# Last attention: exps at the head of ScalarE's step, and queries and keys projected and read in two halves

**Profiler page.** The page is one execution under the profiler, slowest core; times in us unless marked ns, Lnnn a source line. Parts: engine busy times, 40 slices in busy tenths (PEclk is TensorE's granted clock), DMA queues, the critical chain, the costliest instruction groups (busy, mean ns, idle before and its releaser), DMA issues. The chain is left out here.

```text
span 2669.4 us, 41674 instructions
## 1 busy us (share of the span) xinstructions
PE 2340.3 (88%) x12420; PEld 1535.0 (58%) x12420; DVE 1607.7 (60%) x5264; ACT 1295.2 (49%) x3755; POOL 1267.8 (47%) x1301
## 2 busy tenths in 40 slices
PE   5999999996999999999999599992688898699992
PEld 4888888883455555555555456551344444566661
DVE  5767667666766766766775533335756764643334
ACT  4444444444656656656666344432266575343332
POOL 2444444440555555555555168870534320038883
PEclk9999999997999999999999589995789999699996
DMA  5000000011000000000000735553000000515554
GB/s 175 1 16 16 16 16 16 16 52 44 1 1 1 1 1 1 1 1 1 1 1 1 258 67 86 86 81 92 0 1 1 1 1 1 208 39 86 86 86 122
DMA packets 72819, 112.30 MB, mean 42 GB/s; under 512 B 11505, under 2 KB 59633, under 8 KB 72241
## 3 DMA queue, kind: packets, MB, share of 16 engines
q0 software_dynamic: 30336, 42.73, 9.7%
q1 hardware_dynamic: 42304, 67.38, 7.3%
HBM read 80.72 MB, written 36.32 MB: 44 GB/s over the span
## 5 line engine op out<-in xcount | busy, mean ns | idle before, releaser
L1220 POOL TENSOR_TENSOR b_sm<-b_sm,b_rden 128x128 f32<-128x128 f32 (+3 forms) x512 | 355.3, 721 | 356.4 <-DVE b_rden L1173 356.3
L1113 ACT ACTIVATE b_sm<-b_sm,b_mn 128x128 f32<-128x128 f32 (+3 forms) x512 | 284.9, 568 | 22.7 <-DVE b_mn L1165 21.6
L1104 ACT ACTIVATE b_pt<-b_t 128x128 f32<-128x128 f32 (+3 forms) x512 | 195.7, 439 | 143.1 <-PE b_t L1042 142.9
L1165 DVE CUSTOM_DVE_ANT_0 b_sm<-b_f,maskB 128x128 f32<-128x128 f32 (+3 forms) x512 | 233.6, 489 | 2.3 <-issue 1.2
L1032 PE MATMUL b_f<-b_k,b_q 64*128 64x128 f32 (+3 forms) x1024 | 209.3, 485 | 29.0 <-DVE b_prod L1154 15.0
L1154 DVE SCALAR_TENSOR_TENSOR b_prod<-b_f,b_sin 32x512 f32<-32x512 f32 x320 | 219.8, 687 | 4.3
L2319 DVE TENSOR_REDUCE c_nm<-c_first 128x2 f32<-128x1024 f32 x128 | 155.5, 1221 | 89.6 <-PE c_first L2053 89.4
L1590 POOL DMA_INDIRECT XN<-rows,m_slots x158 | 156.9, 993 | 94.1 <-issue 47.2
L536 POOL TENSOR_TENSOR a_q<-a_prod 128x512 f32<-128x512 f32 x64 | 81.7, 1277 | 238.7 <-DVE a_prod L424 237.9
L1042 PE MATMUL b_t<-ident,b_sm 128*128 128x128 f32 x1280 | 193.7, 282 | 1.0 <-ACT b_pt L1104 0.8
L1042 PEld LDWEIGHTS b_t<-ident,b_sm 128*128 128x128 f32 x1280 | 142.6, 141 | 87.6 <-issue 60.1
(11 more groups left out here) (327 smaller groups left out, 5253.0 us busy)
## 6 DMA issues: line engine op xcount, KB each, us to landing
WM<-in_m_w_dram SPq DMA_DIRECT2D x4, 3072.0 KB, 17.1
WM<-in_m_w_dram SPq DMA_DIRECT2D x4, 2432.0 KB, 14.4
acc<-in_zeros_dram SPq DMA_DIRECT2D x3, 2176.0 KB, 14.6
n_part<-acc SPq DMA_DIRECT2D x12, 512.0 KB, 7.8
a_wa<-in_a_wa_dram SPq DMA_DIRECT2D x8, 512.0 KB, 4.4
b_w<-in_b_w_dram SPq DMA_DIRECT2D x1, 3072.0 KB, 11.0
XN<-rows,m_slots POOLq DMA_INDIRECT x158, 2.8
X<-in_x_dram SPq DMA_DIRECT2D x4, 512.0 KB, 5.7
```

The lines of the kernel that those rows point to most:

```text
L1104: act.activation(pt[:, M % 2, head, 0:t + 1, t * P:(t + 1) * P], back_bank(("t", S, head))[:, 0:keys(t)].rearrange("p (k n) -> p k n", n=P ...
L1113: act.activation(sm[:, s, 0:keys(t)], sm[:, s, 0:keys(t)], ACT.Exp, scale=-1.0, bias=mn[:, s:s + 1], accum_out=den[:, s:s + 1]).then_inc(s ...
L1165: dve.tensor_tensor_reduce(sm[:, s, 0:keys(t)], front_bank(("s", S, head))[:, 0:keys(t)], mask[:, SEQ - keys(t):SEQ], 1.0, -3 * NEG, ALU.a ...
L1220: pool.tensor_tensor(sm[:, s, 0:keys(t)], sm[:, s, 0:keys(t)], rden[:, s:s + 1].to_broadcast([P, keys(t)]), ALU.mult).then_inc(s_pn, 1)
```

**Old kernel.**

| | before |
|---|---|
| median of 3 runs | 2670.75 us (2668.85 to 2671.43) |
| profiled execution | 2671.59 us, span 2669.4 us |
| busy share of the span | TensorE 88%, VectorE 60%, ScalarE 49%, GpSimd 47% |
| TensorE busy and granted clock, 2000 to 2100 us | 89.59 of 100 us, 0.95 |
| TensorE busy and granted clock, 2100 to 2200 us | 89.93 of 100 us, 0.98 |
| VectorE's maxima (L2319), 1911 to 2270 us | 128, 155.5 us busy, 89.4 us idle before them for the scores |
| projection of 512 columns, four matmuls at 2007.78 | 1.98 us, the next TensorE work starts at 2009.69 |
| projection of 256 columns, four matmuls at 2038.51 | 1.13 us, the next TensorE work starts at 2039.57 |
| read of 512 columns (L2256), of 256 columns (L2263) | 0.69 us, 0.42 us |

**Reference program.**

```python
q = (layernorm(x, ln_q_g, ln_q_b) @ Wq + bq).reshape(b, c, HEAD, HD).transpose(0, 2, 1, 3)
kv = (layernorm(x, ln_kv_g, ln_kv_b) @ Wkv + bkv).reshape(b, c, 2, HEAD, HD)
k = kv[:, :, 0].transpose(0, 2, 1, 3)
v = kv[:, :, 1].transpose(0, 2, 1, 3)
q = apply_rotary(q * scale, x)
k = apply_rotary(k * scale, x)
qn = layernorm(q, ln_h_g, ln_h_b)
kn = layernorm(k, ln_h_g, ln_h_b)
logits = jnp.einsum('bhqd,bhkd->bhqk', qn, kn) / jnp.sqrt(jnp.float32(HD))
att = jax.nn.softmax(logits, axis=-1)
a = jnp.einsum('bhqk,bhkd->bhqd', att, v)
return a.transpose(0, 2, 1, 3).reshape(b, c, d) @ Wo + bo
```

**Patch.** ScalarE's exps come first in its step, ahead of the copy of the maxima and the copy of the queries that are turned again. The projection of a tile's queries and keys, one block of 512 columns that VectorE reads in one instruction, becomes two blocks of 256 columns on two steps (0 and 1, 3 and 4, ...), each read by an instruction of its own; the products that follow stay on their steps and wait for both.

```diff
--- before.py
+++ after.py
@@ -1933,8 +1933,9 @@
             pairs.append(("first", turned_first(s)))
         if tile_at(s, KEYS_AT, 2) is not None:
             pairs.append(("keys", tile_at(s, KEYS_AT, 2)))
-        if tile_at(s, PROJ_AT, 3) is not None:
-            singles.append(("qk", tile_at(s, PROJ_AT, 3)))
+        for j in range(2):
+            if tile_at(s, PROJ_AT + j, 3) is not None:
+                singles.append(("qk"[j], tile_at(s, PROJ_AT + j, 3)))
         if tile_at(s, V_AT, 1) is not None:
             singles.append(("v", tile_at(s, V_AT, 1)))
         if group_at(s, O_AT) is not None:
@@ -2011,15 +2012,16 @@
                     if at == 0:
                         return
                     kind, n = singles[at - 1]
-                    pe.wait_ge({"qk": s_bq, "v": s_bv, "o": s_at, "a": s_af, "out": s_ye}[kind], n + 1)
+                    done = 2 * n + 1 if kind == "q" else 2 * n + 2 if kind == "k" else n + 1
+                    pe.wait_ge({"q": s_bq, "k": s_bq, "v": s_bv, "o": s_at, "a": s_af, "out": s_ye}[kind], done)
 
                 def project(kind, n):
                     single_free((kind, n))
-                    cols = slice(0, W2) if kind == "qk" else slice(W2, 3 * DIM)
+                    first = {"q": 0, "k": DIM, "v": 2 * DIM}[kind]
                     for k in range(KD):
-                        x = pe.matmul(p_x[:, 0:cols.stop - cols.start], c.HT[:, k, n * P:(n + 1) * P], w[:, k, cols],
+                        x = pe.matmul(p_x[:, 0:DIM], c.HT[:, k, n * P:(n + 1) * P], w[:, k, first:first + DIM],
                                       start=(k == 0), stop=(k == KD - 1))
-                    x.then_inc(s_pqk if kind == "qk" else s_pv0, 1)
+                    x.then_inc(s_pv0 if kind == "v" else s_pqk, 1)
 
                 def turn_keys(n):
                     pe.wait_ge(s_hi, n + 1)
@@ -2133,8 +2135,9 @@
                         turn_q("first", grp, s_trq)
                     if tile_at(s, KEYS_AT, 2) is not None:
                         turn_keys(tile_at(s, KEYS_AT, 2))
-                    if tile_at(s, PROJ_AT, 3) is not None:
-                        project("qk", tile_at(s, PROJ_AT, 3))
+                    for j in range(2):
+                        if tile_at(s, PROJ_AT + j, 3) is not None:
+                            project("qk"[j], tile_at(s, PROJ_AT + j, 3))
                     if tile_at(s, V_AT, 1) is not None:
                         project("v", tile_at(s, V_AT, 1))
                     if group_at(s, O_AT) is not None:
@@ -2214,12 +2217,12 @@
                 act.wait_ge(s_z, 1)
                 for s in range(FIRST_STEP, LAST_STEP):
                     b, i = s // PER_BATCH + 1, s % PER_BATCH
+                    if 0 <= s - SECOND < NP:
+                        exps(s - SECOND)
                     if s % GROUP == 0 and 0 <= s // GROUP - 1 < GROUPS_ALL:
                         max_high(s // GROUP - 1)
                     if turned_again(s) is not None:
                         copy_q("again", turned_again(s), s_tr2, s_q2)
-                    if 0 <= s - SECOND < NP:
-                        exps(s - SECOND)
                     if turned_first(s) is not None:
                         copy_q("first", turned_first(s), s_trq, s_qe)
                     if tile_at(s, KEYS_AT, 2) is not None:
@@ -2248,12 +2251,13 @@
                         x = dve.scalar_tensor_tensor(dst[:, :, :], src[:, :, :], f, norm, ALU.mult, ALU.mult)
                     x.then_inc(s_tab, 1)
 
-                def read_qk(n):
-                    dve.wait_ge(s_pqk, n + 1)
+                def read_qk(n, j):
+                    dve.wait_ge(s_pqk, 2 * n + j + 1)
                     if n >= TB:
                         dve.wait_ge(s_lo, n - TB + 1)
                         dve.wait_ge(s_lq, TB)
-                    dve.tensor_tensor(qk[:, n % TB, :], p_x[:, :], bias[:, 0:W2], ALU.add).then_inc(s_bq, 1)
+                    own = slice(j * DIM, (j + 1) * DIM)
+                    dve.tensor_tensor(qk[:, n % TB, own], p_x[:, 0:DIM], bias[:, own], ALU.add).then_inc(s_bq, 1)
 
                 def read_v(n):
                     b, t = n // TB, n % TB
@@ -2266,7 +2270,7 @@
                 def cos_products(n):
                     t = n % TB
                     dve.wait_ge(s_tab, n // TB + 1)
-                    dve.wait_ge(s_bq, n + 1)
+                    dve.wait_ge(s_bq, 2 * n + 2)
                     dve.wait_ge(s_r, n)
                     if n // TB >= 3:
                         dve.wait_ge(s_y, (n // TB - 2) * 2)
@@ -2369,8 +2373,9 @@
                         copy_o(group_at(s, GROUP - 1 + SECOND + LAG))
                     if i == 0 and b < BATCH:
                         tables_of(b)
-                    if tile_at(s, PROJ_AT, 3) is not None:
-                        read_qk(tile_at(s, PROJ_AT, 3))
+                    for j in range(2):
+                        if tile_at(s, PROJ_AT + j, 3) is not None:
+                            read_qk(tile_at(s, PROJ_AT + j, 3), j)
                     if tile_at(s, 1, 3) is not None:
                         cos_products(tile_at(s, 1, 3))
                     if tile_at(s, 4, 3) is not None:
@@ -2398,7 +2403,7 @@
                 def sin_products(n):
                     t = n % TB
                     pool.wait_ge(s_tab, n // TB + 1)
-                    pool.wait_ge(s_bq, n + 1)
+                    pool.wait_ge(s_bq, 2 * n + 2)
                     pool.wait_ge(s_r, n)
                     if n // TB >= 3:
                         pool.wait_ge(s_y, (n // TB - 2) * 2)
```

**Predicted.** TensorE, busy about nine tenths of the last attention, was taken to set the pace, losing mostly to waits for exps. Terms -13 + 5 + 3 + 1 - 1 = -5 us gave 2665 us, range 2655 to 2675.

**After the run.** The edit hardly moved the run time (+0.33%).

The changed kernel takes 2679.16 us in the median (2674.52 to 2681.12) where the kernel before, run beside it, takes 2669.14 us. The ratio is 1.0033 with a 95% interval of 1.0026 to 1.0040, which at 2670 us is 8.8 us more (6.9 to 10.7).

What follows compares the result with a forecast made beforehand.

Steps and rivals of the forecast that it cites:

- 13 us won in the waits of the transposed scores for the exps: Last attention: exps first removes 13 of TensorE's 21.9 us of waits, on every eighth step and on steps turning queries again.
- 5 us lost in the last batch: Last batch, 32 steps: the copy of the turned queries waits for later scores' exps, 1.2 us, four times.
- 1 us for the first batch's projections: First batch, projections with nothing beside them: the halves can't overlap, so another 1 us is lost.
- 1 us won: Shared tile: the shorter block spares some exps a wait, perhaps 1 us.
- The term of TensorE's extra time: Split projection: about 0.2 us more of TensorE for each of 16 tiles, 3 us, some hidden.
- VectorE's second step at 4.1 us: Second step of three: read, products and two sums behind the maximum take about 4.1 us on VectorE.
- The rival of the prediction: Projecting steps: VectorE sets the pace, removed stalls become waits for maxima, about 2679 us; slower had chance 0.18.

**Why the prediction was wrong.**

**The exps at the head of ScalarE's step: right in direction and near in the net, though both terms were too large.** I took 13 us won in the waits of the transposed scores for the exps, and 5 us lost in the last batch, 8 us net. With this order alone the kernel took 2663.74 us against 2671.18, 6.1 us less by the ratio of 0.9977 (2.9 to 9.1). In its trace TensorE's waits for exps fall by 6.9 us (21.9 to 15.0), about half of the 13. Where the kernel before and this one both ran at full clock, twelve projecting steps took 31.04 us for 32.30 and twenty others 52.82 for 54.61; three times both, an estimate for the 96 steps, is 9.2 us. The last 31 steps of scores lengthen by 2.58 us (61.49 to 64.07) for the forecast 5. There each of the four turns does delay the next maximum by 1.17 us (three times 2.82 or 2.83 us for 1.66, once 4.95 for 3.78), 4.7 us together; against it, steps 96 to 99 take 4.17 us for 6.22, which I had not set off. Some 9 won and 2.6 lost stand for 13 and 5, and that the net comes so near the forecast 8 is in part luck.

**The split of the projection: wrong, and this is the step that failed.** I gave it 3 us of TensorE's time, 1 us for the first batch's projections and 1 us won, 3 us together. With the split alone, without the new order of the exps, the kernel took 2685.95 us, ratio 1.0065, 17.4 us slower. This is the main cause of the measured 1.0033: beside the exps' 6 us of gain the split loses about 15 us (1.0033 against 0.9977), for the forecast 3.

**The term of TensorE's extra time did not show.** With both halves projected into one bank on two steps, one read of both, and the products one step later, the kernel took 2663.12 us (0.9971), no more than with the projection whole (0.9977).

**What costs instead is twofold, and the prediction had neither with its size.** The first is a chain. The halves share one tile, so TensorE may project the keys only when VectorE has read the queries, and VectorE reads them at their place in its step, behind a maximum of 1.2 us. I wrote that the halves can't overlap, but counted 1 us for it in the first batch and nothing elsewhere. With this chain in place and the products moved out of the way the kernel took ratio 1.0013; without it, 0.9971: 11.2 us. In the traces of these two kernels it is 5.0 us ahead of the first scores and 4.6 us in the first 96 steps (252.11 for 247.55 us). It shows as waits of TensorE before a projection (1.79 us where it projects a tile's keys at the low clock, 1.47 us at full clock). The first maximum comes 51.2 to 53.5 us after the first projection in the five traced kernels with the chain, and 44.9 to 48.9 us in the five without. The granted clock of TensorE in the first 22 us of the projections is 0.50 to 0.55 in the five with it, nearly the lower level of 1.2 GHz throughout, and 0.66 to 0.85 in the others. In the chained kernels each block there is followed by 0.5 us or more of waiting for a read; in the trace after, a half takes 2.08 us at the low clock and 1.13 at the high. So part of what the chain costs there is a low clock; that the waits are what kept it low fits all ten traces but wasn't tested by itself.

**The second is the place of the products.** The second read moved to the step of the products, which VectorE and GpSimd then start at the same moment. Before, VectorE had a maximum in between, and GpSimd began during it. Run together, VectorE's pair of products takes 1.30 us, where it took 1.13 in the kernel before and 0.75 with GpSimd's elsewhere; GpSimd's take 0.98 and 0.92 us for 0.74. I priced VectorE's second step at 4.1 us by durations of a kernel in which they met less, and as a rival only. The Trainium skill, page "SBUF — State Buffer", section "Who interferes with whom", says that a VectorE instruction with two SBUF inputs contends with a GpSimd instruction that reads SBUF; both kinds of product have two SBUF inputs, and the trace agrees with the slowing. The same section of the Trainium skill calls the port pair that the two engines share an exclusive lock. Here the four products, 0.75 and 1.48 us when apart, were done within 1.9 us of the first one's start, less than their sum of 2.23 us, so in part they overlapped, and the measurement decides. Moving the products one step later in the changed kernel brought 5.3 us (1.0033 to 1.0013), holding GpSimd's behind VectorE's 4.8 us (to 1.0015); with one read, where no chain hides it, the place costs 12.8 us (1.0019 against 0.9971). Even the unsplit projection loses 5.6 us when it is put on the products' step (0.9998 against 0.9977).

**The clock carries much of both, and the prediction had no term for it.** In the first twelve projecting steps, where over half of those steps' loss falls (31.17 us for 25.84), TensorE was busy for 22.0 us instead of 17.3 with the same columns, at a granted clock of 0.73 for 0.93. With nothing split and the projection on the products' step these twelve steps took 33.91 us at 0.75, against 25.85 us at 0.92 with the projection in its old place. At full clock in both, the same move cost only 1.5 us in twelve steps (32.55 for 31.05). Over the timed executions the granted clock of the whole span has a median of 0.936 to 0.937 for the kernel before, 0.933 for the changed one, 0.931 with the split alone and 0.940 with both faults out. An estimate from these: the share not granted is 168 to 171 us of 2669 before and some 180 us of 2679 after, 9 to 11 us more, the size of the 8.8 us measured; it is an upper bound for what the clock took, as TensorE also waits within it. The edits are what changed between these kernels, so the split stays the cause. How far it costs through its waits and how far through the lower clock was not separated.

**The rival of the prediction had the right time, 2679 us, for half of the reason.** It held that VectorE's second step of three would set the pace of the projecting steps. These did become slower (101.28 us for 92.08 in 36 steps), in part by the clock. But it took the exps' gain for lost, and that gain is there in the other steps (157.10 for 166.70 us, with some help of a higher clock in steps 44 to 64), and it did not have the chain. That its figure agrees with the measured one to a microsecond is chance.

**What stays open.** The two faults overlap: mended singly they bring 4 to 5 us each, together 16.5 us (the overlap of 7.5 us is known to about 5 us either way). How the overlap comes about (most likely a stall of VectorE for the keys hides a slower pair of products, and the other way about) was not measured. The gap of 4 us to the first scores between the kernel before (48.90 us) and the one with the exps' order alone (44.92 us) is not the order's, since no exps run there: the projections ran at 0.66 of the clock in one execution and at 0.85 in the other.

**What to carry to other kernels.**

Before splitting a block that goes through a single buffer, ask where in the reader's program order the first half is read: the second half starts only there, and a free-running producer becomes one in lock step with its consumer. Ask too which instructions now become ready at the same moment on VectorE and GpSimd, since two products that read SBUF slow each other, and a maximum that stood between them was worth keeping. And when two faults sit on one path, mending either shows little: the pair has to be tried together.

**What the runs showed of the hardware.**

- A pair of VectorE products of 128x256 from SBUF takes 0.75 us with GpSimd's products elsewhere and 1.30 us together with them; GpSimd's go from 0.74 to 0.98 and 0.92 us. Reductions of PSUM on VectorE (1.21 to 1.23 us) did not slow GpSimd's products, which took 0.74 us beside them.
- In the 30 us ahead of the first projection TensorE was busy for some 8 us, at a granted clock of 0.50 to 0.53, in all ten kernels. With blocks of four matmuls (256 columns) and waits of 0.5 to 2.2 us between them, it was at 0.50 to 0.55 for the first 22 us of the projections in five kernels, busy for 15.7 to 17.1 us of them. Of the five with blocks of 512 columns, or two halves back to back, four had 0.81 to 0.85 and were busy for only 9 to 11 us of the same stretch; the fifth had 0.66 and 14.4 us. A block of 256 columns took 2.08 us at the lower level of 1.2 GHz and 1.13 us at 2.4 GHz.
